# The mixing stage of a four-layer decoder: where the residual of the time mixture is added

## Chip, cores and metric

The kernel runs on one core of one Trainium2 chip, as one launch. The metric is the device time of that core in microseconds (us). TensorE, VectorE, ScalarE, GpSimd and SyncE each run their own instruction stream in order, and they wait for one another by counting semaphores.

## What is computed

The reference is a decoder of four layers on x of 4 x 256 x 256 (batch, tokens, channels), f32, with a context of the same shape. Each layer adds an attention, a cross-attention and a feed-forward part to x. The stage of this document is the second layer's "attention", which is a time mixture followed by a channel mixture, without attention:

```
xn = _layernorm(x)                       # the layer's own norm
h = _layernorm(xn, ln1_g, ln1_b)
hp = _shift(h)                           # the token before, zero for the first
xr, xk, xv = mu * h + (1.0 - mu) * hp    # one mu each
r = sigmoid(xr @ Wr.T);  k = xk @ Wk.T;  v = xv @ Wv.T
ek = exp(tm_u + k);  wkv = ek * v / (ek + 1e-8)
y = xn + (r * wkv) @ Wout.T              # the residual of the time mixture
h2 = _layernorm(y, ln2_g, ln2_b);  h2p = _shift(h2)
xr2, xk2 = mu * h2 + (1.0 - mu) * h2p
y = y + sigmoid(xr2 @ cWr.T) * (relu(xk2 @ cWk.T) ** 2 @ cWv.T)
x = x + y
```

## The kernel before

The 1024 tokens lie in eight tiles of 128 (partition = token), worked in four groups `g` of two tiles, which is one batch element each. `X` holds the running x and `H` the rows handed from part to part. The program is a sequence of blocks, one for a stage; inside a block each engine has its own list of steps, written out by hand, and runs them strictly in that order. `mixing()` is the block in question. It runs from about 263 to 339 us of the span.

What the functions do, in the order of the stage:

- VectorE norms x twice per group: `norm_first` writes `N` (for the products), `base` writes `H` (the rows xn, which are the residual). Semaphore `mx_based` counts the tiles of `H`.
- TensorE turns `N` (`turn_first`), ScalarE pads the turned rows with gain and shift into `AP`, VectorE mixes them with the token before into `XM` (`mix_first`), TensorE multiplies with Wr, Wk and Wv (`products`), ScalarE takes sigmoids, VectorE gates (`gate_values`, semaphore `mx_vals`).
- TensorE's `out(g)`: for each of the group's two tiles a product of the identity matrix with `H`, which puts the residual into the PSUM bank `bank_out(g)`, and two products with Wout that accumulate on it. The semaphore `mx_out` counts groups.
- ScalarE's `keep(g)` copies the bank to `H`; semaphore `mx_kept`.
- VectorE's `measure_out(g)` waits for `mx_kept`, takes statistics and moments of `H`; ScalarE's `root(1, g, 2)` takes the root; VectorE's `norm_out(g)` writes `N`. `add_kept(g)` adds `H` to `X`.
- TensorE's `turn_second(g)`, ScalarE's `pad_second(g)` and VectorE's `mix_second(g)` do turn, pad and mix for the channel mixture. `key_products(g)` are eight passes with cWk (`mx_ck`) and eight with cWr (`mx_cr`, into `bank_out(g)` again); `value_products(g)` the ones with cWv. VectorE's `add_gated(g)` and `norm_last(g)` end the stage.
- `bias_products(a, b)` belong to a later stage: products of one column each with twenty weight blocks, done here in `bank_out(3)` in three portions (ten, four and six). Ahead of the first portion TensorE waits for all four `mx_kept`.

An f32 product shows as two passes in the trace, so ten bias products are twenty rows. TensorE's order after the products is `out(0..3)`, `turn_second(0)`, `turn_second(1)`, first bias portion, `key_products(0)`, `turn_second(2)`, second bias portion, `key_products(1)`, and so on. VectorE's order after the gating is:

```
measure_out(0); add_kept(0); measure_out(1); norm_out(0); measure_out(2); norm_out(1)
add_kept(1); mix_second(0); measure_out(3); norm_out(2); mix_second(1); norm_out(3)
mix_second(2); add_kept(2); mix_second(3)
```

Of the kernel before, what the change touches and what calls it, by code (L numbers as in the profile page):

```python
# [16 lines left out]
ALU = mybir.AluOpType  # L17
ACT = mybir.ActivationFunctionType
AX = mybir.AxisListType.X

P = 128
B, T, D = 4, 256, 256
TT = B * T // P
KD = D // P
# [119 lines left out]
def build_decoder(nc, x, ctx, wa, wb, wl, w2s, w2u, w2d, vec, rowv, const, out):  # L144
    es = ExitStack()

    def sb(name, shape, dt=F32):
        return es.enter_context(nc.sbuf_tensor(name, shape, dt))

    def sem(name):  # L150
        return es.enter_context(nc.semaphore(name))

    X = sb("X", [P, TT, D])
    H = sb("H", [P, TT, D])
# [17 lines left out]
    def part(store, at, name, k=None):  # L172
        a, n = at[name]
        v = store[:, a:a + n]
        return v if k is None else v.rearrange("p (k n) -> p k n", k=k)

    wA = lambda name, k=None: part(WA, A_AT, name, k)
# [7 lines left out]
    ident = cst("ident")  # L185
# [29 lines left out]
    S = {n: sem(n) for n in names}  # L215
# [1436 lines left out]
    def mixing():  # L1652
# [7 lines left out]
        with ExitStack() as st:  # L1660
            def tmp(name, shape, dt=F32):
                return st.enter_context(nc.sbuf_tensor(name + tag, shape, dt))
# [5 lines left out]
            RR = tmp("RR", [P, KD, B * T])  # L1668
# [6 lines left out]
            two = lambda g: slice(2 * g, 2 * g + 2)  # L1675
            cols = lambda g: slice(g * T, (g + 1) * T)
            pair = lambda bank: PS[:, bank, :].rearrange("p (k n) -> p k n", k=2)
# [3 lines left out]
            bank_out = lambda g: (0, 1, 3, 6)[g]  # L1681
            bank_cv = lambda g: (2, 5, 4, 7)[g]

            with nc.Block() as block:
                @block.vector
                def _(dve):
                    def measure(which, g, src):
                        for t in (2 * g, 2 * g + 1):
                            dve.bn_stats(stats[which][:, t, :], src(t)).then_inc(S["stats"], 1)
                        for t in (2 * g, 2 * g + 1):  # L1690
                            dve.wait_ge(S["stats"], d["stats"] + TT * which + t + 1)
                            dve.bn_aggr(mom[which][:, t, :], stats[which][:, t, :]).then_inc(S["moments"], 1)
# [37 lines left out]
                        dve.tensor_tensor(r, r, pair(bank_v(g)), ALU.mult).then_inc(S["mx_vals"], 1)  # L1730

                    def measure_out(g):
                        dve.wait_ge(S["mx_kept"], g + 1)
                        measure(1, g, lambda t: H[:, t, :])

# [51 lines left out]
                    gate_values(3)  # L1787

                    measure_out(0)
                    add_kept(0)  # L1790
                    measure_out(1)
                    norm_out(0)
                    measure_out(2)
                    norm_out(1)
                    add_kept(1)
# [22 lines left out]
                def _(pe):  # L1818
# [34 lines left out]
                    def out(g):  # L1853

                        pe.wait_ge(S["mx_vals"], g + 1)
                        pe.wait_ge(S["mx_based"], 2 * g + 2)
                        if g < 2:
                            pe.wait_ge(S["mx_padded"], KD * (g + 3))
                        else:
                            pe.wait_ge(S["mx_sig"], 3 * (g + 1))  # L1860
                        for t in (2 * g, 2 * g + 1):
                            to = PS[:, bank_out(g), t % 2 * D:(t % 2 + 1) * D]
                            pe.matmul(to, ident, H[:, t, :], start=True, stop=False)
                            for k in range(KD):
                                last = pe.matmul(to, RR[:, k, t * P:(t + 1) * P], wA("wout", KD)[:, k, :], start=False,
                                                 stop=k == KD - 1)
                        last.then_inc(S["mx_out"], 1)

# [46 lines left out]
                    for g in range(B):  # L1915
                        out(g)
# [21 lines left out]
                @block.scalar  # L1938
                def _(act):
                    def root(which, g, at):  # L1940
                        act.wait_ge(S["moments"], d["moments"] + TT * which + 2 * g + 2)
                        act.activation(std[:, at, two(g)], mom[which][:, two(g), 1], ACT.Sqrt, bias=cst("eps")).then_inc(S["mx_std"], 1)

                    def root_twice(g):
                        root(0, g, 0)
                        act.activation(std[:, 1, two(g)], mom[0][:, two(g), 1], ACT.Sqrt, bias=cst("eps2"), scale=1.0 + EPS
                                       ).then_inc(S["mx_std"], 1)

                    def pad(g, bank, gain, shift, count):
                        act.wait_ge(S["mx_turned"], count + g + 1)  # L1950
                        for k in range(KD):
                            act.activation(AP_[:, k, g, 1:T + 1], PS[:, bank, k * T:(k + 1) * T], ACT.Identity,
                                           bias=shift[:, k:k + 1], scale=gain[:, k:k + 1]).then_inc(S["mx_padded"], 1)

                    def pad_first(g):
                        pad(g, turn_a(g), vv("ln1_g"), vv("ln1_b"), 0)

                    def pad_second(g):

                        act.wait_ge(S["mx_mixed"], 3 * KD * (g + 1))  # L1960
                        pad(g, turn_c(g), vv("ln2_g"), vv("ln2_b"), B)

                    def sigmoids(g):
                        act.wait_ge(S["mx_r"], g + 1)
                        act.activation(RR[:, :, cols(g)], pair(bank_r(g)), ACT.Sigmoid).then_inc(S["mx_sig"], 1)
                        act.wait_ge(S["mx_k"], g + 1)
                        for k in range(KD):
                            act.activation(EK[:, k, cols(g)], PS[:, bank_k(g), k * T:(k + 1) * T], ACT.Sigmoid,
                                           bias=us[:, k:k + 1]).then_inc(S["mx_sig"], 1)

                    def keep(g):
                        act.wait_ge(S["mx_out"], g + 1)
                        act.activation(H[:, two(g), :], pair(bank_out(g)), ACT.Copy).then_inc(S["mx_kept"], 1)

                    def squares(g):
                        act.wait_ge(S["mx_ck"], g + 1)
                        v = EK[:, :, cols(g)]
                        act.activation(v, pair(bank_v(g)), ACT.Relu).then_inc(S["mx_relu"], 1)
                        act.wait_ge(S["mx_relu"], g + 1)
                        act.activation(v, v, ACT.Square).then_inc(S["mx_squared"], 1)  # L1980

                    def gates(g):
                        act.wait_ge(S["mx_cr"], g + 1)
                        act.activation(N[:, two(g), :], pair(bank_out(g)), ACT.Sigmoid).then_inc(S["mx_gate"], 1)

                    root_twice(0)
                    root_twice(1)
                    pad_first(0)
                    root_twice(2)
                    pad_first(1)  # L1990
                    root_twice(3)
                    pad_first(2)
                    pad_first(3)
                    for g in range(B):
                        sigmoids(g)
                    for g in range(B + 3):
                        if g < B:
                            keep(g)
                        if 1 <= g <= B:
                            root(1, g - 1, 2)  # L2000
                        if 3 <= g <= B + 2:
                            pad_second(g - 3)
                        if g == 5:
                            squares(0)
                            gates(0)
                    for g in range(1, B):
                        squares(g)
                        gates(g)
                    for g in range(B):
                        root(2, g, 3)  # L2010
# [1187 lines left out]
```

## Time and profile before

| | |
|---|---|
| median of 3 runs | 1171.09 us (1167.62 to 1173.74) |
| the profiled execution: its own time | 1173.02 us |
| its span, first to last instruction | 1171.3 us |
| TensorE matmul, busy share of the span | 90% |
| VectorE, ScalarE, GpSimd | 66%, 49%, 33% |
| mean granted clock of TensorE | 0.968 |

Shares are averages over all stages; what counts here is read from the stage between 263 and 339 us. In the rows below, times are us from the start of the span. A timeline row gives start, duration, engine, line, operation, the written and the read tiles with their shapes, the number of instructions merged into the row, and in brackets the idle time just before it with the instruction that ended it. PE is TensorE, DVE is VectorE and ACT is ScalarE. The granted clock is a share of full speed.

### The profile page before, as it was taken

Reading aid. Unit: us, or ns where it says so; the run is one execution under the profiler, and the core shown is the slowest. Engines: PE = TensorE matmul, PEld = TensorE weight load, DVE = VectorE, ACT = ScalarE, POOL = GpSimd, SP = SyncE. Lnnn points to the kernel's source line nnn. Section 1 sums busy time; section 2 is a strip of 40 time slices with the busy share of each in tenths; the row PEclk is TensorE's granted clock in tenths of the full one; section 3 lists DMA queues with packets and bytes.
Section 4 is the critical chain, followed back from the end, with each engine's and each line's share of the span. In section 5 each row is a group of like instructions: output and inputs, shape, how many; then the busy total and the mean of one; then the engine's idle time right before and its main releaser. Section 6 shows DMA issues by size and latency. Waiting matters only on the chain. (4 is left out here: it accounts for less than half of the span.)

```text
span 1171.3 us, 22560 instructions
## 1 busy us (share of the span) xinstructions
PE 1058.0 (90%) x8162; PEld 657.3 (56%) x8177; DVE 778.7 (66%) x2357; ACT 572.6 (49%) x1193; POOL 384.9 (33%) x499
## 2 busy tenths in 40 slices
PE   5779989998989999899998989899999999867898
PEld 3447645567855554455665545467777555543455
DVE  6753468659668654567887678673454777969755
ACT  3859425564425624374555266516433154547443
POOL 2445403000001210033666425437776033843000
PEclk9889999998999999999999899999999999987999
DMA  9100000000031030000000000536665400000001
GB/s 376 59 1 3 1 1 2 1 1 2 1 157 79 2 144 1 0 1 3 2 3 2 1 2 2 194 109 206 187 193 151 144 1 2 2 1 0 1 1 37
DMA packets 23486, 60.74 MB, mean 52 GB/s; under 512 B 3681, under 2 KB 12009, under 8 KB 22480
## 3 DMA queue, kind: packets, MB, share of 16 engines
q1 hardware_dynamic: 18864, 48.92, 11.9%
q0 software_dynamic: 4512, 10.37, 3.0%
q8 instruction: 67, 1.10, 0.4%
q14 instruction: 43, 0.35, 0.1%
HBM read 52.95 MB, written 8.29 MB: 52 GB/s over the span
## 5 line engine op out<-in xcount | busy, mean ns | idle before, releaser
L977 ACT ACTIVATE PT<-PS 128x384 f32<-128x384 f32 (+1 forms) x320 | 153.2, 530 | 162.0 <-PE PS L721 115.9
L872 DVE CUSTOM_DVE_ANT_0 junk<-PS,TRI 128x128 bf16<-128x128 f32 (+1 forms) x384 | 111.0, 352 | 2.4 <-PE PS L702 2.4
L702 PE MATMUL PS<-KS,QM 32*128 32x128 f32 (+1 forms) x768 | 90.1, 344 | 8.7 <-ACT PT L977 1.6
L702 PEld LDWEIGHTS PS<-KS,QM 32*128 32x128 f32 x768 | 73.6, 184 | 41.2 <-issue 21.9
L270 PE MATMUL PS<-identb 128*128 128x512 bf16 x355 | 89.0, 390 | 3.7 <-PEq L481 1.1
L721 PE MATMUL PS<-QM,KS 32*128 32x256 f32 (+1 forms) x768 | 88.6, 348 | 0.5 <-ACT PT L977 0.2
L1058 POOL TENSOR_TENSOR OD<-OD 128x256 f32<-128x256 f32 x16 | 11.6, 728 | 226.7 <-DVE OD L932 226.7
L1036 POOL TENSOR_SCALAR_AFFINE_SELECT PT<-PT 128x512 f32<-128x512 f32 x96 | 60.4, 636 | 69.8 <-ACT PT L977 69.8
L791 PE MATMUL PS<-PT,VM 128*32 128x256 f32 (+1 forms) x1024 | 72.7, 359 | 8.5 <-POOL PT L1036 7.9
L1307 POOL TENSOR_TENSOR ROT<-RC,RS 128x512 f32<-128x512 f32 x16 | 20.3, 1270 | 148.6 <-DVE RS L1296 145.8
L721 PEld LDWEIGHTS PS<-QM,KS 32*128 32x128 f32 x768 | 65.8, 184 | 3.3 <-issue 2.7
L2393 PE MATMUL PS<-WU,XT 128*128 x188 | 63.6, 461 | 0.3 <-ACT XT L2487 0.3
L270 PEld LDWEIGHTS PS<-identb 128*128 128x128 bf16 x355 | 32.4, 99 | 46.2 <-issue 16.6
L2207 DVE SCALAR_TENSOR_TENSOR HB<-HA,ROW,GB 128x512 f32<-128x512 f32 x40 | 30.0, 751 | 39.6 <-ACT HA L2142 39.2
L2705 POOL DMA_INDIRECT chosen<-YB,DEST x47 | 48.1, 1022 | 18.8 <-issue 11.6
L2690 POOL DMA_INDIRECT XB<-token_rows,FROM x47 | 46.3, 985 | 20.7 <-issue 11.3
L2142 ACT ACTIVATE HA<-PS,VEC 128x512 f32<-128x512 f32 x42 | 28.7, 687 | 48.8 <-PE PS L2061 48.8
L2413 PE MATMUL PS<-WD,HIDT 128*128 128x256 f32 x188 | 48.2, 380 | 0.0
L426 PE MATMUL PS<-CST,H 128*128 128x128 f32 x128 | 23.3, 315 | 25.9 <-DVE H L332 25.6
L2553 DVE TENSOR_TENSOR HID<-PS,AE 128x176 f32<-128x176 f32 x47 | 16.0, 341 | 43.8 <-ACT AE L2493 43.7
L881 DVE TENSOR_REDUCE MA<-PS 128x4 f32<-128x1024 f32 x32 | 38.9, 1220 | 8.8 <-PE PS L702 7.6
L2061 PE MATMUL PS<-GH,WB 128*128 128x512 f32 x84 | 43.4, 599 | 0.6 <-ACT GH L2125 0.6
(399 smaller groups left out, 2649.2 us busy)
## 6 DMA issues: line engine op xcount, KB each, us to landing
WD<-w2d_in SPq DMA_DIRECT2D x47, 256.0 KB, 3.4
WU<-w2u_in SPq DMA_DIRECT2D x1, 5632.0 KB, 18.2
WA<-wl_in SPq DMA_DIRECT2D x1, 5137.0 KB, 16.1
GB<-gate_rows SPq DMA_DIRECT2D x8, 512.0 KB, 7.5
WU<-chosen SPq DMA_DIRECT2D x16, 256.0 KB, 5.7
WB<-wb_in SPq DMA_DIRECT2D x1, 3208.0 KB, 19.2
WA<-wa_in SPq DMA_DIRECT2D x1, 2560.0 KB, 16.0
WA<-w2s_in SPq DMA_DIRECT2D x6, 384.0 KB, 17.0
```

Source lines behind the costliest of these rows:

```text
L270: pe.matmul(PS[:, bank, :].rearrange("p (a n) -> p a n", a=4), identb[:], identb[:].rearrange("p (a n) -> p a n", a=1).to_broadcast([P, 4, ...
L702: return pe.matmul(PS[:, s, m * T:m * T + n], queries(U, v)[rows, m * P:(m + 1) * P], keys(U, v)[rows, 0:n], start=True, stop=True, skip_g ...
L721: last = pe.matmul(bank, keys(U, v)[rows, n * P:(n + 1) * P], queries(U, v)[rows, lo:hi], start=n == 0, stop=r > 1, skip_group_check=True, ...
L791: last = pe.matmul(PS[at:at + 32, 7, side + lo:side + hi], VM[:, U % 2, n, h * P + at:h * P + at + 32], PT[:, g % 3, s, n * T:n * T + hi - ...
L872: last = dve.tensor_tensor_reduce(junk[:, s, m * P:m * T + P], PS[:, s, m * T:m * T + (m + 1) * P], TRI[:, (1 - m) * P:T], 1.0, NEG, ALU.a ...
L977: act.activation(PT[:, g % 3, st_slot(k), 0:W], PS[:, st_bank(g, k), 0:W], ACT.Exp, scale=scale).then_inc(S["at_exp"], 1)
L1036: pool.affine_select(v, v, [[0, 4], [1, P]], ALU.is_ge, 0.0, base=0, channel_multiplier=-1).then_inc(S["at_masked"], 1)
L2061: pe.matmul(PS[:, n % 2, :], w, GH[:, c * CH:(c + 1) * CH], start=True, stop=True).then_inc(S["up_ps"], 1)
L2393: last = pe.matmul(up_bank(b), XT[:, b % 2, k * P:(k + 1) * P], mine[:, k * 2 * I2:(k + 1) * 2 * I2], start=k == 0, stop=k == KD - 1)
L2413: last = pe.matmul(down_bank(b), HIDT[:, b % 2, k * P:(k + 1) * P], WD[:, b % RINGW, k * D:(k + 1) * D], start=k == 0, stop=k == 1)
L2690: pool.indirect_dma_start(XB[:, j, :], None, token_rows, bass.IndirectOffsetOnAxis(FROM[:, b:b + 1], 0)).then_inc(S[f"x_slot{j}"], 16)
L2705: pool.indirect_dma_start(chosen, bass.IndirectOffsetOnAxis(DEST[:, b:b + 1], 0), YB[:, b % RINGE, :], None, bounds_check=SPARE_ROW - 1, o ...
```

## The change

In `out(g)` the identity product and the wait for `mx_based` go; the first product with Wout now starts the accumulation. ScalarE's `keep(g)` goes. VectorE's `measure_out(g)` first waits for `mx_out` and `mx_based`, adds the PSUM bank to `H` in place, and counts `mx_kept` itself. All other waits for `mx_kept` stay as they are.

```diff
--- before.py
+++ after.py
@@ -1730,6 +1730,9 @@
                         dve.tensor_tensor(r, r, pair(bank_v(g)), ALU.mult).then_inc(S["mx_vals"], 1)
 
                     def measure_out(g):
+                        dve.wait_ge(S["mx_out"], g + 1)
+                        dve.wait_ge(S["mx_based"], 2 * g + 2)
+                        dve.tensor_tensor(H[:, two(g), :], pair(bank_out(g)), H[:, two(g), :], ALU.add).then_inc(S["mx_kept"], 1)
                         dve.wait_ge(S["mx_kept"], g + 1)
                         measure(1, g, lambda t: H[:, t, :])
 
@@ -1853,16 +1856,14 @@
                     def out(g):
 
                         pe.wait_ge(S["mx_vals"], g + 1)
-                        pe.wait_ge(S["mx_based"], 2 * g + 2)
                         if g < 2:
                             pe.wait_ge(S["mx_padded"], KD * (g + 3))
                         else:
                             pe.wait_ge(S["mx_sig"], 3 * (g + 1))
                         for t in (2 * g, 2 * g + 1):
                             to = PS[:, bank_out(g), t % 2 * D:(t % 2 + 1) * D]
-                            pe.matmul(to, ident, H[:, t, :], start=True, stop=False)
                             for k in range(KD):
-                                last = pe.matmul(to, RR[:, k, t * P:(t + 1) * P], wA("wout", KD)[:, k, :], start=False,
+                                last = pe.matmul(to, RR[:, k, t * P:(t + 1) * P], wA("wout", KD)[:, k, :], start=k == 0,
                                                  stop=k == KD - 1)
                         last.then_inc(S["mx_out"], 1)
 
@@ -1968,10 +1969,6 @@
                             act.activation(EK[:, k, cols(g)], PS[:, bank_k(g), k * T:(k + 1) * T], ACT.Sigmoid,
                                            bias=us[:, k:k + 1]).then_inc(S["mx_sig"], 1)
 
-                    def keep(g):
-                        act.wait_ge(S["mx_out"], g + 1)
-                        act.activation(H[:, two(g), :], pair(bank_out(g)), ACT.Copy).then_inc(S["mx_kept"], 1)
-
                     def squares(g):
                         act.wait_ge(S["mx_ck"], g + 1)
                         v = EK[:, :, cols(g)]
@@ -1994,8 +1991,6 @@
                     for g in range(B):
                         sigmoids(g)
                     for g in range(B + 3):
-                        if g < B:
-                            keep(g)
                         if 1 <= g <= B:
                             root(1, g - 1, 2)
                         if 3 <= g <= B + 2:
```

The rows of the two programs that follow are instructions in program order, with the semaphores that each waits for. On VectorE, from `add_kept(1)` over `mix_second(0)` to `measure_out(3)`, before (L1746 is `add_kept`, L1717 and L1721 the mixture, L1689 and L1692 the statistics):

```order
L1746 TENSOR_TENSOR X<-X,H 128x512 [waits mx_kept]
L1717 TENSOR_TENSOR DF<-AP 128x2x256 [waits mx_padded,dve_chain]
L1721 SCALAR_TENSOR_TENSOR XM<-DF,VEC,AP 128x256 [waits mx_diff]
L1721 SCALAR_TENSOR_TENSOR XM<-DF,VEC,AP 128x256 x3
L1689 BN_STATS stats<-H 128x6 [waits mx_kept]
L1689 BN_STATS stats<-H 128x6
```

and now (lines are three higher from here on):

```order
L1749 TENSOR_TENSOR X<-X,H 128x512 [waits mx_kept]
L1717 TENSOR_TENSOR DF<-AP 128x2x256 [waits mx_padded,dve_chain]
L1721 SCALAR_TENSOR_TENSOR XM<-DF,VEC,AP 128x256 [waits mx_diff]
L1721 SCALAR_TENSOR_TENSOR XM<-DF,VEC,AP 128x256 x3
L1735 TENSOR_TENSOR H<-PS,H 128x512 [waits mx_based,mx_out]
L1689 BN_STATS stats<-H 128x6 [waits mx_kept]
```

The fourth count of `mx_kept` now comes from the row at L1735, which stands behind the four mixes of group 0.

On TensorE, from the last group's `out` to the start of `key_products(0)`, before (L1863 is the identity product, L1865 the product with Wout, L1823 the turns, L1895 the bias products, L1830 the key products):

```order
L1863 MATMUL PS<-H,CST 128x256 [waits mx_sig,mx_based,mx_vals]
L1865 MATMUL PS<-WA,RR 128x256 x2
L1863 MATMUL PS<-H,CST 128x256
L1865 MATMUL PS<-WA,RR 128x256 x2
L1823 MATMUL PS<-CST,N 128x128 [waits mx_normed,mx_sig]
L1823 MATMUL PS<-CST,N 128x128 x3
L1823 MATMUL PS<-CST,N 128x128 [waits mx_normed,mx_sig]
L1823 MATMUL PS<-CST,N 128x128 x3
L1895 MATMUL PS<-ROW,WB 128x1 [waits mx_kept,bias_gelu]
L1895 MATMUL PS<-ROW,WB 128x1 x9
L1830 MATMUL PS<-XM,WA 128x256 [waits mx_vals,mx_mixed]
```

and now:

```order
L1866 MATMUL PS<-WA,RR 128x256 [waits mx_sig,mx_vals]
L1866 MATMUL PS<-WA,RR 128x256 x3
L1826 MATMUL PS<-CST,N 128x128 [waits mx_normed,mx_sig]
L1826 MATMUL PS<-CST,N 128x128 x3
L1826 MATMUL PS<-CST,N 128x128 [waits mx_normed,mx_sig]
L1826 MATMUL PS<-CST,N 128x128 x3
L1896 MATMUL PS<-ROW,WB 128x1 [waits mx_kept,bias_gelu]
L1896 MATMUL PS<-ROW,WB 128x1 x9
L1833 MATMUL PS<-XM,WA 128x256 [waits mx_vals,mx_mixed]
```

Two instructions of a group's six are gone; the bias products keep their wait and their place ahead of the key products.

On ScalarE, from the second copy to the pad of group 0, before (L1973 is the copy, L1942 the root, L1952 the pad):

```order
L1973 ACTIVATE H<-PS 128x512 [waits mx_out] x2
L1942 ACT_TABLE_LOAD
L1942 ACTIVATE std<-mom,CST 128x2 [waits moments]
L1973 ACTIVATE H<-PS 128x512 [waits mx_out]
L1942 ACTIVATE std<-mom,CST 128x2 [waits moments]
L1973 ACTIVATE H<-PS 128x512 [waits mx_out]
L1942 ACTIVATE std<-mom,CST 128x2 [waits moments]
L1952 ACTIVATE AP<-PS,VEC 128x256 [waits mx_turned,mx_mixed]
```

and now:

```order
L1943 ACT_TABLE_LOAD
L1943 ACTIVATE std<-mom,CST 128x2 [waits moments] x3
L1953 ACTIVATE AP<-PS,VEC 128x256 [waits mx_turned,mx_mixed]
L1953 ACTIVATE AP<-PS,VEC 128x256
L1943 ACTIVATE std<-mom,CST 128x2 [waits moments]
```

The three roots stand next to each other, and the pad of group 0 is still behind the third.

## Rows read from the trace of the kernel before

**Rows 1.** Timeline of TensorE, from the output products to the second key products.

```profile
293.07 0.59 PE L1863 MATMUL PS<-H,CST 128*128 128x256 f32 x2
293.50 1.03 PE L1865 MATMUL PS<-WA,RR 128*128 128x256 f32 x4
...
303.43 1.04 PE L1823 MATMUL PS<-CST,N 128*128 128x128 f32 x8
304.37 2.36 PE L1895 MATMUL PS<-ROW,WB 128*128 128x1 f32 x20
307.09 3.54 PE L1830 MATMUL PS<-XM,WA 128*128 128x256 f32 x8 [0.35 <-DVE XM L1721]
310.46 1.89 PE L1889 MATMUL PS<-WA,XM 128*128 128x256 f32 x8
...
312.19 0.60 PE L1823 MATMUL PS<-CST,N 128*128 128x128 f32 x4
312.62 0.95 PE L1895 MATMUL PS<-ROW,WB 128*128 128x1 f32 x8
313.44 1.97 PE L1830 MATMUL PS<-XM,WA 128*128 128x256 f32 x8
```

**Rows 2.** Timeline of ScalarE: first copy, table load, third root and first pad.

```profile
295.86 0.60 ACT L1973 ACTIVATE H<-PS 128x512 f32<-128x512 f32 x1 [3.48 <-PE PS L1865]
...
299.06 1.28 ACT L1942 ACT_TABLE_LOAD   x1
...
304.12 0.29 ACT L1942 ACTIVATE std<-mom,CST 128x2 f32<-128x2 f32 x1
304.31 1.01 ACT L1952 ACTIVATE AP<-PS,VEC 128x256 f32<-128x256 f32 x2
```

**Rows 3.** Timeline of VectorE, from the statistics of group 0 to those of group 3.

```profile
296.49 0.75 DVE L1689 BATCH_NORM_STATS2 stats<-H 128x6 f32<-128x256 f32 x2 [2.46 <-ACT H L1973]
...
301.67 0.75 DVE L1689 BATCH_NORM_STATS2 stats<-H 128x6 f32<-128x256 f32 x2
302.34 0.30 DVE L1692 BATCH_NORM_AGGREGATE mom<-stats 128x2 f32<-128x6 f32 x2
302.56 0.13 DVE L1738 RECIPROCAL rstd<-std 128x2 f32<-128x2 f32 x1
302.73 0.74 DVE L1741 TENSOR_SCALAR N<-H,mom,rstd 128x256 f32<-128x256 f32 x2
303.38 0.69 DVE L1746 TENSOR_TENSOR X<-X,H 128x512 f32<-128x512 f32 x1
305.43 0.69 DVE L1717 TENSOR_TENSOR DF<-AP 128x512 f32<-128x512 f32 x1 [1.36 <-ACT AP L1952]
306.15 1.67 DVE L1721 SCALAR_TENSOR_TENSOR XM<-DF,VEC,AP 128x256 f32<-128x256 f32 x4
307.75 0.74 DVE L1689 BATCH_NORM_STATS2 stats<-H 128x6 f32<-128x256 f32 x2
```

**Rows 4.** Timeline of the end of the stage: VectorE's tail and the next stage.

```profile
331.11 0.69 DVE L1751 TENSOR_TENSOR N<-N,PS 128x512 f32<-128x512 f32 x1 [2.15 <-PE PS L1905]
...
339.47 1.28 ACT L977 ACT_TABLE_LOAD   x1 [1.62 <-PEq L1684]
```

**Rows 5.** Windows: length, busy time of PE, PEld, DVE, ACT, POOL, then PEclk, DMA.

```profile
266.00:272.60 6.60, 4.73 (x14) 3.48 (x15) 6.46 (x18) 2.41 (x6) 0.00 (x0) 0.50 0.00 1
272.80:306.80 34.00, 33.93 (x175) 30.02 (x173) 26.18 (x69) 14.47 (x29) 0.00 (x0) 1.00 0.00 1
307.00:310.20 3.20, 3.11 (x7) 2.52 (x8) 2.71 (x11) 1.21 (x3) 0.00 (x0) 0.50 0.00 0
```

**Rows 6.** Timeline of TensorE: the first turn of the stage.

```profile
266.15 1.11 PE L1823 MATMUL PS<-CST,N 128*128 128x128 f32 x4 [4.08 <-DVE N L1705]
```

**Rows 7.** Timeline of VectorE: an add with a PSUM operand and the statistics behind it.

```profile
263.56 0.69 DVE L1696 TENSOR_TENSOR X<-PS,X 128x512 f32<-128x512 f32 x1
264.29 0.75 DVE L1689 BATCH_NORM_STATS2 HEAD_STATS<-X 128x6 f32<-128x256 f32 x2
```

## The prediction

> **What bounds the stage now.** I first read the timelines of the three engines through the mixing stage, then the granted clock there. On TensorE [rows 1] the eight identity products stand among the sixteen products with `wout`: a pair of identity passes starts at 293.07 us and the next work at 293.50, so one identity product holds the engine 0.43 us, and the whole block runs without a gap from 293.07 to 303.43. Then come the turns of groups 0 and 1 (303.43), the first ten `bias_products` (304.37) and a gap of 0.35 us that ends with VectorE's `XM`. `key_products(0)` starts at 307.09; its second half starts at 310.46 and is over at 312.19. From there to 313.44 and on no row of TensorE shows a gap.
>
> ScalarE [rows 2] idles 3.48 us before its first copy, which takes 0.60. VectorE [rows 3] then idles 2.46 us for that copy. The mixture of group 0 (`mix_second(0)`) starts at 305.43 after 1.36 us of waiting for the padded rows, which ScalarE writes from 304.31, behind the root at 304.12. So the block with the identity products does lie on the way to 307.09: products, copy, root, pad, mix.
>
> The end of the stage hangs on TensorE [rows 4]: VectorE waits 2.15 us for the last value products but one, runs its tail, and the next stage's first ScalarE row is at 339.47. Hence the exchange rate: what moves 312.19 moves 339.47 by as much, since TensorE is packed from there, and what happens earlier counts only through 312.19.
>
> **What goes.** Eight identity products: 8 × 0.43 = 3.44 us of TensorE, each group's block falling from 2.58 to 1.72 us. Four copies of 0.60 us on ScalarE. TensorE's wait for `mx_based` costs nothing now (VectorE has long made the base rows, no gap stands at 293.07), so its loss gains nothing.
>
> **What comes.** Four adds on VectorE, 128x512 f32 with one operand in PSUM. The same form stands earlier in this stage, at 0.69 us, and the statistics that follow it start 0.73 us after it [rows 7]. I take 0.73 each. No row has this form with `H` as the target, but nothing in it differs; at worst an add costs its full 0.69 plus a wake-up of some 0.1.
>
> **What is queued behind what.** The row orders above show the point that decides. Before, the fourth `mx_kept` came from ScalarE, which had nothing else to do. Now it comes from VectorE's fourth add, and that stands in VectorE's order behind `mix_second(0)`. TensorE waits for the fourth `mx_kept` ahead of the first `bias_products`, and `key_products(0)` stands behind those. Ten bias products that used to fill the wait for `XM` now begin only after `XM` is finished.
>
> **Walking it through**, with the steps that VectorE's rows show [rows 3]: statistics 0.67, aggregate 0.22, reciprocal 0.17, normalised pair 0.65, `add_kept` 0.69, difference 0.72, four mixes 1.60.
> - The first group's products end at about 294.95 (from 293.07, eight passes: seven steps of 0.43 / 2 = 0.215, and the last pass 0.59 − 0.215 = 0.38 long). First add 294.98, statistics 295.71, aggregate 296.38, `add_kept(0)` 296.60.
> - Second add 297.30, aggregate 298.70. ScalarE's root needs 296.68 plus at most the 1.28 of its table load [rows 2], so it is there in time: reciprocal 298.92, rows of group 0 at 299.10 to 299.83.
> - TensorE ends its products at 300.1 and turns group 0 at 299.9 to 300.5.
> - Third add 299.75, aggregate 301.15, rows of group 1 until 302.28, `add_kept(1)` until 302.89. ScalarE's third root is behind that aggregate: 301.48; pad at 301.67 to 302.68. TensorE turns group 1 at 302.35 to 302.95, after an idle stretch of about 1.9 us.
> - `mix_second(0)`: difference 302.9 (before: 305.43), mixes 303.62 (before: 306.15). Fourth add at 305.22, done at 305.91.
> - First bias product at 305.98 (before: 304.37), after another idle stretch of some 3.0 us on TensorE.
>
> So VectorE is 2.5 us early and TensorE's bias products are 1.6 us late. At full clock, eight later bias passes take 313.44 − 312.62 = 0.82 us [rows 1], 0.103 each, so the first twenty take 2.1 and `key_products(0)` starts at 308.1, which is **1.0 us later** than 307.09, though its input was there at 304.5.
>
> **The clock.** TensorE ran at 1.00 of its clock (the 2.4 GHz level) from 272.8 to 306.8 and at 0.50 (1.2 GHz) from 307.0 to 310.2 [rows 5]: the level fell after the turns and the one-column bias products, and the eight passes of the first half of `key_products(0)` took 3.37 us instead of 8 × 0.215 = 1.72. The lower level also stands from 266.0 to 272.6, with an idle time of 4.08 us ahead of it [rows 6]. In the changed kernel the stretch of little work is longer: from 300.1 to 305.98 TensorE has some 1.1 us of turns and otherwise nothing, where it used to run products until 303.2. I therefore expect the lower level already under the bias products, which adds to them. At 0.50 four transposes took 1.11 us [rows 6], of which three intervals of about 0.22; at 1.00 eight took 0.94 from 303.43 to 304.37, 0.117 each. Scaled by the two clock levels, a bias pass takes 2 × 0.103 = 0.206 us and twenty take 4.1 us; no row shows them at 0.50, so between 2.1 and 4.1 is open. I take 4.1: the idle stretches of 1.9 and 3.0 us are nearer to the 4.08 us than to none.
>
> The Trainium skill ("TensorE: Matmul & The Clock Gate", section "HAM oscillation — how this bites in real kernels") says that gaps in the matmul stream send the clock back to its half rate, so that each burst after such a gap starts slow. It speaks against a change that thins out TensorE's work ahead of a burst. This trace agrees at 266.0, after 4.08 us of idling; just before 307.0 it shows the level fall with no gap longer than 0.35 us, so there thin work was enough. [...]
>
> **The sum.** Bias products 305.98 to 310.1; first half of `key_products(0)` at 0.50, 3.4 as from 307.09 to 310.46, to 313.5; second half at full clock, 1.73 as in the row at 310.46, to 315.3. Against 312.19 that is **+3.1 us**, carried unchanged to 339.47 and to the end: the blocks behind this one issue their loads themselves (`late_loads` stands in the next), so they shift as a whole. The saved 3.44 us of TensorE and 2.4 us of ScalarE turn into idle time.
>
> The profiled execution took 1173.02 us; the median of the three runs is 1171.09. I put the 3.1 on the median: **1174.2 us** (on the profiled execution 1176.1).
>
> **Rivals.**
> - *Clock as before*: low only under the first half of `key_products(0)`. +1.0, 1172.1 us. For it: where the level falls within a thin stretch is not fixed by any row. Chance 0.20.
> - *Clock stays up*: then key products 308.1 to 311.5, −0.7, 1170.4 us. Against it: thinner work than that which already let it fall. Chance 0.09.
> - *The saving is kept.* If bias products did not hold up key products (if they were cheap to finish before `XM`, or the fourth add came first), `key_products(0)` would start at 304.55, 2.5 us earlier: 1168.6 us. This is what the engines' sums suggest; the row order speaks against it. Chance 0.06.
> - *Clock low for longer, the other side.* If the level stays at 0.50 through the second half too, another 1.7: +4.8, 1175.9 us (chance 0.15). It becomes slower by over 0.5% (5.9 us) only when the turn of group 2 and the next bias products are at 0.50 as well, 0.43 + 0.82 more: +6.1, 1177.2 us. That needs the low level for 13 us from 305.98 on; the longest in this stretch of rows is 6.6 us. Chance 0.06.
>
> **Numbers.** The forecast itself (+2 to +4, 1173 to 1175.2) has 0.44. The three runs before lie 6.1 us apart, so 0.5% is about what a measurement of this kernel can tell from no change, and I widen the cases from −2.5 to +6.1 by the 1 to 2 us that a median of such runs may be off: **1169.3 to 1178.8**. Nearly all cases lie within 0.5%; with that scatter over them I give slower 0.19, same 0.76, faster 0.05.
>
> **What the changed profile would show.** Right: output products back to back for some 6.9 us instead of 10.35; VectorE's adds at about 0.69 us each; TensorE idle around the turn of group 1 for about 2 and 3 us; the first bias product released by VectorE's fourth add, 1.5 us or so later than before relative to the block's start; key products starting with no wait behind them; PEclk at 0.50 through the bias products and the first key products. Wrong, if the bias products start before the mixes of group 0 end, if the clock is 1.00 there, or if the value products do not move together with the key products.

## The result, and the profile after

The changed kernel takes 1176.64 us (median of 20 runs, 1171.53 to 1180.1); the kernel before, run beside it, 1172.93 us (20 runs, 1167.44 to 1176.83). The ratio is 1.0035, 95% interval 1.0022 to 1.0049: slower by 4.1 us, 2.6 to 5.7. That is inside the 0.5% that the prediction called no change, on its slower side, and the time lies in the stated range. It is 2.4 us over the forecast of 1174.2; 1.8 of these come from the kernel before, whose median over 20 runs is 1172.93, while the three runs of the forecast had 1171.09. The profiled execution of the changed kernel is its longest: 1180.1 us, span 1178.4 us, mean granted clock 0.959.

To compare executions, I measure a stretch: from the first output product (293.07 us before) to the next stage's first ScalarE row (339.47), 46.40 us before [rows 1, 4]. TensorE's timeline after:

```profile
293.91 7.07 PE L1866 MATMUL PS<-WA,RR 128*128 128x256 f32 x32
300.82 0.61 PE L1826 MATMUL PS<-CST,N 128*128 128x128 f32 x4
303.23 0.63 PE L1826 MATMUL PS<-CST,N 128*128 128x128 f32 x4 [1.80 <-DVE N L1744]
306.87 4.40 PE L1896 MATMUL PS<-ROW,WB 128*128 128x1 f32 x20 [3.01 <-DVE H L1735]
311.12 3.67 PE L1833 MATMUL PS<-XM,WA 128*128 128x256 f32 x8
314.63 1.89 PE L1890 MATMUL PS<-WA,XM 128*128 128x256 f32 x8
316.36 0.60 PE L1826 MATMUL PS<-CST,N 128*128 128x128 f32 x4
```

The four groups' output products take 6.91 us (293.91 to 300.82) instead of 10.36. Then TensorE idles 1.80 us before the second turn, and 3.01 us before the first bias product, which VectorE's `H` releases. Key products start at 311.12, without any wait of their own. VectorE's timeline after:

```profile
295.84 0.69 DVE L1735 TENSOR_TENSOR H<-PS,H 128x512 f32<-128x512 f32 x1 [0.97 <-PE PS L1866]
296.56 0.75 DVE L1689 BATCH_NORM_STATS2 stats<-H 128x6 f32<-128x256 f32 x2
...
303.72 0.69 DVE L1717 TENSOR_TENSOR DF<-AP 128x512 f32<-128x512 f32 x1
304.44 1.67 DVE L1721 SCALAR_TENSOR_TENSOR XM<-DF,VEC,AP 128x256 f32<-128x256 f32 x4
306.04 0.68 DVE L1735 TENSOR_TENSOR H<-PS,H 128x512 f32<-128x512 f32 x1
```

The first add starts when its products end and takes 0.69 us, with the statistics 0.72 behind it. The mixes of group 0 stand at 304.44, which is 10.53 us after the first output product (before 13.08): VectorE is early. The fourth add follows them at 306.04, and its end releases TensorE. The windows after, columns as in [rows 5]:

```profile
290.00:304.00 14.00, 12.06 (x59) 10.15 (x58) 10.82 (x29) 4.52 (x9) 0.00 (x0) 1.00 0.01 1
304.40:314.40 10.00, 7.54 (x28) 6.94 (x29) 7.21 (x21) 1.20 (x3) 0.00 (x0) 0.50 0.00 0
314.80:340.00 25.20, 25.12 (x130) 20.73 (x129) 15.13 (x39) 12.35 (x21) 0.00 (x0) 1.00 0.00 1
```

The clock is at 0.50 (1.2 GHz) for 10 us, under the bias products and the whole first half of `key_products(0)`. Before it was some 3.2 us, under that first half alone. The end of the stage in the timeline:

```profile
335.28 0.69 DVE L1754 TENSOR_TENSOR N<-N,PS 128x512 f32<-128x512 f32 x1 [2.15 <-PE PS L1906]
...
343.63 1.28 ACT L977 ACT_TABLE_LOAD   x1 [1.62 <-PEq L1684]
```

The stretch is 343.63 − 293.91 = 49.72 us, 3.32 longer. Of the profiled executions' difference of 7.1 us in span, 0.84 lies ahead of the stretch and 2.94 behind it. A second execution of the changed kernel takes 831.74 us from the end of the stretch to the end of its span, the kernel before 831.83, the first 834.77, so these 2.94 us are not a fixed price of the change.

### The profile page after: what moved, and what is told of

The parts are those of the page before. It is cut to its first block and busy times, and to the rows that moved or that the text cites. A ratio compares the mean times of both kernels' runs of the same rounds, so it can differ in the third digit from the quotient of the medians.

```text
span 1178.4 us, 22546 instructions
## 1 busy us (share of the span) xinstructions
PE 1061.8 (90%) x8161; PEld 659.9 (56%) x8161; DVE 781.1 (66%) x2361; ACT 570.3 (48%) x1189; POOL 384.7 (33%) x499
## 5 line engine op out<-in xcount | busy, mean ns | idle before, releaser
L2954 PE MATMUL PS<-parts,WA 128*128 128x512 bf16 x192 | 43.7, 379 | 0.0
```

What stands on the lines that cost most here:

```text
L2954: last = pe.matmul(PS[:, 2 * c + half, :], w[:, k, i * P:(i + 1) * P], parts[:, j, k, c * CH:(c + 1) * CH], start=k == 0 and j == 0, stop= ...
```

## The experiments

All stretches, each from one profiled execution, and the ratio of the times to those of the kernel before on the same chip (20 executions of the changed kernel, 4 of the kernel in which VectorE copies, 11 or 12 of the others):

| kernel | first bias product, us after the first output product | first key product | stretch, us | ratio, 95% interval |
|---|---|---|---|---|
| before | 11.30 | 14.02 | 46.40 | |
| before, again | 11.30 | 14.01 | 46.39 | |
| before, idle products among the bias products | 11.30 | 14.52 | 45.25 | 1.0004 (0.9986 to 1.0022) |
| VectorE copies, identity products kept | 15.33 | 19.59 | 52.66 | 1.0094 (1.0064 to 1.0125) |
| changed | 12.96 | 17.21 | 49.72 | 1.0035 (1.0022 to 1.0049) |
| changed, again | 12.95 | 17.21 | 49.75 | |
| changed, bias products behind | 17.86 | 11.46 | 50.67 | 1.0055 (1.0037 to 1.0073) |
| changed, fourth add early | 10.65 | 14.91 | 48.54 | 1.0039 (1.0018 to 1.0061) |
| changed, idle products | 12.96 | 15.19 | 46.00 | 1.0028 (1.0010 to 1.0046) |
| early add and idle products | 10.65 | 12.87 | 45.37 | 1.0020 (1.0002 to 1.0037) |
| the same, more idle products | 10.64 | 13.89 | 46.27 | 0.9999 (0.9980 to 1.0018) |
| last group as before | 9.78 | 11.94 | 42.76 | 0.9999 (0.9980 to 1.0018) |
| the same, again | 9.78 | 11.94 | 42.75 | 0.9983 (0.9966 to 1.0001) |
| the same, with idle products | 9.79 | 12.29 | 43.10 | 0.9991 (0.9974 to 1.0008) |

**VectorE copies, identity products kept.** The place of the fourth `mx_kept` alone, without taking work from TensorE:

```diff
 def measure_out(g):
+    dve.wait_ge(S["mx_out"], g + 1)
+    dve.tensor_copy(H[:, two(g), :], pair(bank_out(g))).then_inc(S["mx_kept"], 1)
     dve.wait_ge(S["mx_kept"], g + 1)
...
-    act.activation(H[:, two(g), :], pair(bank_out(g)), ACT.Copy).then_inc(S["mx_kept"], 1)
```

> The kernel before with its identity products, but the four copies from PSUM to H made by VectorE, at the places where the changed kernel has its adds. Order theory: the fourth count of mx_kept again stands behind mix_second(0), bias products start about 15.1 us after the first output product (11.3 before), and the stretch to the next stage's first ScalarE row is 49.6 to 51.7 us (46.40 before). Rival, the loss comes from the missing identity products (thinner work on TensorE): near 46.4 us.

TensorE's timeline of this kernel:

```profile
302.98 1.04 PE L1825 MATMUL PS<-CST,N 128*128 128x128 f32 x8
307.95 4.40 PE L1897 MATMUL PS<-ROW,WB 128*128 128x1 f32 x20 [3.93 <-DVE H L1734]
312.21 3.76 PE L1832 MATMUL PS<-XM,WA 128*128 128x256 f32 x8
315.76 2.40 PE L1891 MATMUL PS<-WA,XM 128*128 128x256 f32 x8
```

TensorE now idles 3.93 us in one piece, ended by VectorE's `H`; the bias products and the key products behind it run slowly. The order theory holds, and the missing identity products are not needed for the loss. The stretch is 0.96 above the forecast's upper end; part of the second half is slow as well (2.24 instead of 1.73 us, 315.76 to 318.00), which is 0.5 of it.

**Bias products behind the key products.**

```diff
+key_products(0)
 pe.wait_ge(S["bias_gelu"], 1)
 pe.wait_ge(S["mx_kept"], B)
 bias_products(0, 10)
-key_products(0)
```

> The changed kernel, with the first ten bias products and their wait for the fourth count of mx_kept moved behind key_products(0). Measure: time from the first output product to the next stage's first ScalarE row, 46.40 us before and 49.72 us changed. Order theory (the bias products held up the key products): key_products(0) starts at about 11.5 us after the first output product (14.0 before, 17.2 changed), first half at the lower clock, bias products behind it, the stretch falls to 46.0 us (45 to 48), the time to that of before within 1 us. Rival, VectorE's four more adds are what lengthens the stage: the stretch stays near 49.7 us. Rival, the clock alone: the bias products leave the thin stretch and the stretch falls only by the part that they lost, about 2 us, to 47.7 us.

TensorE's timeline and the windows of this kernel:

```profile
297.48 0.63 PE L1826 MATMUL PS<-CST,N 128*128 128x128 f32 x4 [1.80 <-DVE N L1744]
299.62 3.78 PE L1833 MATMUL PS<-XM,WA 128*128 128x256 f32 x8 [1.52 <-DVE XM L1721]
303.20 2.98 PE L1890 MATMUL PS<-WA,XM 128*128 128x256 f32 x8
306.02 2.29 PE L1896 MATMUL PS<-ROW,WB 128*128 128x1 f32 x20
...
310.05 3.76 PE L1833 MATMUL PS<-XM,WA 128*128 128x256 f32 x8
313.60 2.90 PE L1890 MATMUL PS<-WA,XM 128*128 128x256 f32 x8
```

```profile
299.40:305.20 5.80, 5.58 (x13) 4.51 (x14) 5.24 (x16) 1.20 (x3) 0.00 (x0) 0.50 0.00 0
305.60:308.40 2.80, 2.80 (x25) 2.75 (x24) 0.85 (x4) 0.00 (x0) 0.00 (x0) 1.00 0.00 0
308.90:315.20 6.30, 6.30 (x19) 5.31 (x19) 2.97 (x6) 4.01 (x6) 0.00 (x0) 0.50 0.00 0
```

`key_products(0)` did start at 11.46, as the order theory said, 5.8 us earlier than in the changed kernel. But the stretch did not fall, it rose by 0.95: nearly all of `key_products(0)` ran at the lower clock (3.58 and 2.82 us for its halves), and behind the first bias products and the turn of group 2, which follow without a gap, the clock was low a second time, under the second bias portion and `key_products(1)` (3.55 and 2.74). My number for this run was wrong: I had put the bias products where they cost nothing in order and had reckoned with one fall of the clock, not two. That the bias products brought about the second one is likely from their place, but no run separates them from the turn.

**Fourth add early.** `measure_out(3)` is split, its add stands ahead of `mix_second(0)`:

```diff
 add_kept(1)
+add_out(3)
 mix_second(0)
 measure_out(3)
```

> The changed kernel, with VectorE's fourth add alone moved ahead of mix_second(0); its statistics stay behind the mixtures. Order theory: the fourth count comes at about 10.6 us after the first output product instead of 12.9, the bias products run while VectorE mixes, key_products(0) starts at 12.7 (full clock) to 14.8 us (lower clock), and the stretch from the first output product to the next stage's first ScalarE row is 45.1 to 47.2 us (46.40 before, 49.72 changed). Rival, VectorE's load lengthens the stage: moving an add changes nothing, 49.7 us.

```profile
303.47 4.40 PE L1901 MATMUL PS<-ROW,WB 128*128 128x1 f32 x20 [0.70 <-DVE H L1735]
307.73 3.76 PE L1838 MATMUL PS<-XM,WA 128*128 128x256 f32 x8
311.28 2.96 PE L1895 MATMUL PS<-WA,XM 128*128 128x256 f32 x8
```

These rows of TensorE's timeline begin with the first bias product, 2.3 us earlier than in the changed kernel relative to the first output product, as forecast. The bias products take 4.26 us to `key_products(0)`, whose halves take 3.55 and 2.80, so the clock was low from the first bias product into the second half. Both start 2.3 us earlier, which is what the place of the add costs in order; the slow second half (1.73 us in the changed kernel) takes 1.1 of that back. So the stretch falls by 1.2 us only, to 48.54, which misses the forecast of 45.1 to 47.2. VectorE's load is the same as in the changed kernel, so it is not what lengthens the stage.

**Idle products.** Identity products into an unused bank keep TensorE busy; nothing else moves:

```diff
 turn_second(0)
+warm(pe, 7, 8)
 turn_second(1)
+warm(pe, 7, 13)
```

> The changed kernel, with idle products of the identity into an unused PSUM bank on TensorE: 8 behind the turn of group 0 and 13 behind that of group 1, so that TensorE has no idle stretch there. The order of the real work is that of the changed kernel. If the clock is most of the cost: bias products still start about 13.0 us after the first output product, but take 2.1 us instead of 4.25, the first half of key_products(0) 1.7 instead of 3.5, and the stretch is about 45.8 us (49.72 changed, 46.40 before). If the wait alone costs and the clock does not: 49.7 us. If the idle products come late and delay the real ones: over 49.7 us.

```profile
304.04 2.97 PE L270 MATMUL PS<-identb 128*128 128x512 bf16 x13
307.21 2.36 PE L1896 MATMUL PS<-ROW,WB 128*128 128x1 f32 x20 [0.20 <-DVE H L1735]
309.44 1.97 PE L1833 MATMUL PS<-XM,WA 128*128 128x256 f32 x8
311.25 1.89 PE L1890 MATMUL PS<-WA,XM 128*128 128x256 f32 x8
```

In these rows of TensorE's timeline the first bias product again waits for VectorE's fourth add, at 12.96 us as in the changed kernel, but the bias products take 2.23 us and the first half of the key products 1.81. The stretch falls by 3.72 us with the order untouched, and the granted clock is 1.00 from 301 to 314 us. So of the changed kernel's 49.72 us, 3.7 are the lower clock. The time did not follow: it stays 1.0028 of before (3.3 us, interval 1.2 to 5.4), though the stretch is 0.4 us under that of before (more on this under the last experiment).

**Idle products in the kernel before.**

```diff
-bias_products(0, 10)
+bias_products(0, 5)
+warm(pe, 7, 3)
+bias_products(5, 10)
+warm(pe, 7, 2)
```

> The kernel before, with 3 idle identity products after the fifth and 2 after the tenth of the first ten bias products. If thin work alone lets the clock fall in the kernel before: it stays at 1.00, the first half of key_products(0) takes 1.7 us instead of 3.4, key_products(0) starts 0.4 us later, and the stretch from the first output product to the next stage is about 45.2 us (46.40 before). If the clock falls all the same: about 46.9 us.

```profile
304.82 1.25 PE L1895 MATMUL PS<-ROW,WB 128*128 128x1 f32 x10
...
307.61 0.59 PE L270 MATMUL PS<-identb 128*128 128x512 bf16 x2
308.04 1.89 PE L1830 MATMUL PS<-XM,WA 128*128 128x256 f32 x8
```

The key products' first half takes 1.72 us here (308.04 to 309.76), and the stretch is as forecast. At full clock the two orders stand at 45.25 (this run, whose key products the idle products delayed by 0.5) and 46.00 us, 0.75 apart, or 1.25 without that delay: the order alone costs about the 1.0 us that the sum had for it. The lower clock costs 3.72 us in the changed kernel and 1.65 here, 2.07 more; with the order's 1.25 that makes the measured 3.32.

**Both remedies together**, the early add with 8 and 3 idle products, and then with 3 and 2 more among the bias products:

> The changed kernel with VectorE's fourth add ahead of mix_second(0) and idle identity products on TensorE, 8 behind the turn of group 0 and 3 behind that of group 1. If order and clock are the two costs and they add: the clock stays at 1.00, bias products start about 10.7 us after the first output product, key_products(0) at 12.8 (14.0 before, 17.2 changed), the turn of group 2 at 16.2 (19.1 before, 22.4 changed), and the stretch from the first output product to the next stage's first ScalarE row is about 43.5 us (46.40 before, 49.72 changed). In the whole time 3 us less than before, if nothing behind the stage gives it back; the run with idle products alone had a stretch 0.4 us under that of before and a median some 3 us above it, so by that rival (what follows the stage gives it back) the time is that of before or above.

> The changed kernel with VectorE's fourth add ahead of mix_second(0), 8 and 3 idle identity products behind the turns of groups 0 and 1, and 3 and 2 more after the fifth and tenth bias product, as in the run on the kernel before, where these kept the clock at 1.00. Then key_products(0) starts at 13.8 us after the first output product, all at full clock, the turn of group 2 at 17.3 (18.1 without the five), and the stretch is 44.5 us (45.37 without them, 46.40 before). If the clock falls all the same: 46 us or more.

TensorE's `key_products(0)` in the first kernel (both halves) and in the second (first half):

```profile
303.85 2.81 PE L1838 MATMUL PS<-XM,WA 128*128 128x256 f32 x8
306.46 2.78 PE L1895 MATMUL PS<-WA,XM 128*128 128x256 f32 x8
```

```profile
306.68 3.54 PE L1838 MATMUL PS<-XM,WA 128*128 128x256 f32 x8
```

Bias and key products started when forecast (10.65 and 12.87; 10.64 and 13.89). But the clock fell in both, for 3 us or so under `key_products(0)`: its halves take 2.61 and 2.62 us in the first, its first half 3.38 in the second, instead of 1.72 each. The stretches are 1.9 and 1.8 us over their forecasts of 43.5 and 44.5, so both missed; the five further idle products, which went with a full clock in the kernel before, did not prevent it here. What keeps the clock was not found by these two.

**The last group as before.** Groups 0 to 2 changed, the last one with identity products and ScalarE's copy, which has a semaphore of its own:

```diff
+if g == 3:
+    pe.matmul(to, ident, H[:, t, :], start=True, stop=False)
...
-pe.wait_ge(S["mx_kept"], B)
+pe.wait_ge(S["mx_last"], 1)
 bias_products(0, 10)
...
+act.wait_ge(S["mx_out"], B)
+act.activation(H[:, two(3), :], pair(bank_out(3)), ACT.Copy).then_inc(S["mx_last"], 1)
```

> A partial undo: groups 0 to 2 as in the changed kernel, the last group as before (identity products on TensorE, copy by ScalarE), and the bias products wait for that copy alone. Order theory: the copy ends at about 8.6 us after the first output product, the bias products follow the turn of group 1 at 9.9 (11.3 before, 13.0 changed) and run while VectorE mixes, key_products(0) starts at 12.0 (14.0 before, 17.2 changed), and the stretch to the next stage's first ScalarE row is 42.8 us (clock at 1.00) to 45.5 us (clock low under the bias products and the first key products), against 46.40 before and 49.72 changed. Rival, the thinner work of TensorE costs whatever the order: 48 us or more.

TensorE's timeline, ScalarE's copy, and the window:

```profile
299.19 0.59 PE L1870 MATMUL PS<-H,CST 128*128 128x256 f32 x2
...
301.78 0.60 PE L1828 MATMUL PS<-CST,N 128*128 128x128 f32 x4
303.33 0.63 PE L1828 MATMUL PS<-CST,N 128*128 128x128 f32 x4 [0.95 <-DVE N L1746]
303.79 2.29 PE L1902 MATMUL PS<-ROW,WB 128*128 128x1 f32 x20
305.95 1.97 PE L1835 MATMUL PS<-XM,WA 128*128 128x256 f32 x8
307.76 1.89 PE L1896 MATMUL PS<-WA,XM 128*128 128x256 f32 x8
```

```profile
301.98 0.60 ACT L1980 ACTIVATE H<-PS 128x512 f32<-128x512 f32 x1 [1.71 <-PE PS L1872]
```

```profile
293.00:332.00 39.00, 38.05 (x204) 32.91 (x203) 30.18 (x81) 17.44 (x32) 0.00 (x0) 1.00 0.00 1
```

The copy ends at 8.57 us, the bias products follow the second turn without a wait, the key products follow them without one, the clock is 1.00, and the stretch is 42.76 us: 3.64 less than before, 6.96 less than in the changed kernel, with three quarters of the change kept. Against the changed kernel with idle products, which runs at full clock too (46.00), it is 3.24 less: so much is the order, and the other 3.72 are the clock. It is the strongest evidence for the order: one group of four put back takes the whole loss of the stretch away, while three of VectorE's four adds stay.

With idle products in this kernel:

> The partial undo of the last group, with 4 idle identity products between the turns of groups 0 and 1 and 2 in the middle of the first bias products. If these keep the clock: 1.00 throughout, key_products(0) at 12.5 us after the first output product, the turn of group 2 at 15.9 (19.1 before), a stretch of 43.2 us. If they do not: 45 to 46 us. In the whole time 3 us less than before if nothing behind the stage gives it back.

The stretch and the turn of group 2 came within 0.1 us of the forecast, the key products 0.2 early (12.29). The idle products had nothing to mend here. The time is 0.9991 of before (0.9974 to 1.0008), 1 us and not 3 below it.

**Second profiles.** Executions of the same programs:

> The kernel before, unchanged, profiled a second time, to see which of its stages differ between two executions of one program. If the granted clock falls at the same places of the program in each execution: the same stretch of 46.40 us and the same lower-clock spell under key_products(0). If it falls by chance within thin stretches: a stretch between 44.7 (no spell there) and 48 us, and differences of 1 to 3 us in other stages too.

> The changed kernel, profiled a second time. By the theory its key products start behind the bias products again, about 17 us after the first output product when the clock is low under the bias products (15 when it is not), and the stretch lies between 46.5 and 51.5 us, with 49.7 the likeliest. The low spell should begin within the idle stretches of TensorE again.

A window of the kernel before, again, and two rows of TensorE's timeline of the changed kernel, again:

```profile
306.60:309.80 3.20, 3.06 (x7) 2.52 (x8) 2.71 (x11) 1.20 (x3) 0.00 (x0) 0.50 0.00 0
```

```profile
304.66 4.40 PE L1896 MATMUL PS<-ROW,WB 128*128 128x1 f32 x20 [3.00 <-DVE H L1735]
308.92 3.70 PE L1833 MATMUL PS<-XM,WA 128*128 128x256 f32 x8
```

The lower clock fell on the first key products again, and in the changed kernel the bias products took 4.26 us again. Stretches repeat within 0.03 us.

**Where the shorter stretch went.** The kernel with the last group as before is 3.6 us shorter in the stage and not measurably shorter as a whole, so I repeated it:

> The partial undo of the last group once more, profiled and timed a second time, because its stretch was 3.6 us shorter than that of before and its time the same. If later stages give the gain back at fixed places: the stretch is 42.8 us again, the part from 674.7 to 740.5 us of the trace of before is again 1.6 us longer than there (67.3 against 65.8 us), and the ratio to before is 1.000 again. If lower-clock spells fall in other places from one execution to the next: the stretch again 42.8 (44.5 with a spell in it), that later part back at 65.8, and a ratio of 0.997 to 1.000.

Parts of the program are measured between the same two ScalarE table loads in each execution, and named by their times in the kernel before. The part from 674.74 to 740.50 us before was 1.58 us longer in the first execution and equal in the second (65.76 us). Windows of the first execution, and of the kernel before:

```profile
676.00:742.00 66.00, 61.02 (x748) 31.86 (x744) 51.44 (x92) 39.39 (x74) 31.82 (x49) 0.97 0.01 2
```

```profile
676.00:742.00 66.00, 60.52 (x760) 32.03 (x760) 51.34 (x92) 40.27 (x76) 31.64 (x48) 1.00 0.01 2
```

The first had a spell of the lower clock there (0.97 on average), the kernel before had none. In the second execution it was the part behind, 740.50 to 755.22 before, that took 1.69 us more, again with a spell:

```profile
738.40:754.80 16.40, 13.68 (x70) 8.68 (x68) 8.40 (x26) 6.22 (x12) 4.96 (x7) 0.90 0.56 221
```

So spells move between executions of one program, and each of these two lost 1.6 to 1.7 us of the stage's gain to one; their spans were 1172.1 and 1171.1 us against 1171.3 of before. Another part of the gain went in both executions at the same place. The next stage, 339.47 to 388.04 us before, in the kernel before, the changed one and the one with the last group as before:

```profile
339.50:388.00 48.50, 46.94 (x552) 24.45 (x552) 36.93 (x96) 23.44 (x47) 8.66 (x12) 0.96 0.36 143
```

```profile
343.60:390.50 46.90, 45.30 (x552) 24.01 (x552) 36.96 (x96) 23.45 (x47) 8.65 (x12) 1.00 0.37 147
```

```profile
336.80:386.10 49.30, 47.76 (x552) 24.91 (x552) 36.95 (x96) 23.41 (x47) 8.65 (x12) 0.95 0.35 140
```

The work is the same and the granted clock is not: 0.96, 1.00 and 0.95. From the end of the stretch to the table load at 404.92 us before, it makes 65.45, 64.83 and 66.37 us, and in the second executions of the three 65.45, 64.80 and 66.32. So 0.9 us of the 3.6 gained is given back right behind the stage in both executions; with idle products in this kernel it is 65.46 us, and nothing is given back there.

Over the whole rest of the span the same shows. It took 831.7 to 831.8 us in four of the fourteen profiled executions (both of the kernel before, the second of the changed kernel, the early add with more idle products) and 834.6 to 836.7 in the other ten. A shorter stretch is therefore not carried one to one to the end. What decides between the two levels was not found; the second ratio, 0.9983 (0.9966 to 1.0001), leaves room for a gain of up to 4 us.

## Why the prediction was right

- **The saved work.** 3.45 us less of output products (3.44 forecast) and no ScalarE copies, and none of it shortened the stage: right.
- **VectorE's walk.** The fourth add was forecast at 12.15 us after the first output product and came at 12.13; first bias product 12.91 against 12.96. The adds took 0.68 to 0.69 us, and the statistics start 0.71 to 0.73 behind them.
- **The new queue.** Bias products behind VectorE's fourth add, key products behind them: shown by the fourth count moved alone (52.66 us), by the early add (48.54), and by the last group put back (42.76).
- **The clock.** The choice of 4.1 us for twenty bias passes, between 2.1 and 4.1, was an estimate without a row; they took 4.25. Their start behind the two gaps was at the lower clock as assumed, and the level ended with the first half of the key products (the second took 1.73), so the rival with the clock low for longer did not come about. The lower clock costs the changed kernel 3.7 us and the kernel before 1.65 (3.37 against 1.72 for the first half of its key products).
- **The exchange rate.** From the turn of group 2 to the next stage it is 27.28 us before (312.19 to 339.47) and 27.27 after (316.36 to 343.63): one to one, as far as the end of the stage. That it is then carried unchanged to the end, as the prediction had it, is not shown: behind the stage the executions differ by up to 4.9 us, and the next stage took 1.63 us less in both executions of the changed kernel, at a granted clock of 1.00 instead of 0.96.
- **The sum.** +3.1 forecast, +3.32 in the stretch: 1.25 for the order (1.0 forecast) and 2.07 for the clock (2.1 in the sum). In the time it is +4.1 (2.6 to 5.7). That the time lies so near the stretch is partly luck: with idle products the stretch was 0.4 us under that of before and the time still 3.3 above it.
- **The rule of the Trainium skill** ("TensorE: Matmul & The Clock Gate", section "HAM oscillation — how this bites in real kernels") is that waits of TensorE send the clock back and the next burst starts slow. The changed kernel's bias products are slow behind two gaps of 1.80 and 3.01 us, both shorter than the gaps that the section warns of, and fast when idle products fill these. That goes the way of the rule without testing it, since the idle products also thicken the thin stretch. The kernel before, and both remedies together, show a fall without such a gap, so the rule does not cover the thin stretches here.

Of the rivals, "the saving is kept" is what the last group as before does in the stage: its key products start at 11.94, against 11.48 in that rival.

## What to carry to other kernels

When a copy moves to another engine, its new place in that engine's order decides, not its price: follow the last count of its semaphore to the first instruction that waits for it, and see what is queued behind that one. Taking work from the bounding engine helps only where something useful can follow at once; here the saving went with a stage 3.3 us longer when the last group's add stood behind the mixes, and three quarters of it with a stage 3.6 shorter when that group stayed as it was. Around stretches of short or one-column products, read the granted clock beside the order: a wait there can cost its own length and then a slower run of what follows. And a gain in one stage is not yet a gain of the kernel; here the 3.6 us were not measurable in the whole time.

## What the runs showed of the hardware

- The clock fell to 0.50 behind a stretch where TensorE's rows were almost gapless but short: in the kernel before (0.35 us of idle time). Five idle products among the bias products went with a full clock in that kernel and with a fall in another.
- Twenty passes of one column took 2.23 us at full clock and 4.25 at 0.50, a factor of 1.9; the eight wide passes of the first half of `key_products(0)` took 1.72 and 3.37 to 3.58, a factor of 2.0 to 2.1.
- Two executions of one program had the same stretch within 0.03 us, while in later stages a spell of the lower clock, worth 1.6 to 1.7 us, stood in one and not in the other.
- A stage whose own program was the same (339.47 to 388.04 us before) took 48.57 us at a granted clock of 0.96 in the kernel before, 46.94 at 1.00 in the changed one and 49.39 at 0.95 in the one with the last group as before, in both executions of each.
